# Products of a unit in four parts, earlier gathers of late rows and later layer-norm steps in a two-layer graph kernel on eight cores

**Profile.** The page is one execution under the profiler, slowest core; times in us unless marked ns, Lnnn a source line. Parts: engine busy times, 40 slices in busy tenths (PEclk is TensorE's granted clock), DMA queues, the critical chain, the costliest instruction groups (busy, mean ns, idle before and its releaser), DMA issues.

```text
span 370.2 us, 3913 instructions; the slowest of 8 cores (355.4 to 370.2 us)
## 1 busy us (share of the span) xinstructions
PE 236.7 (64%) x1368; PEld 115.8 (31%) x1368; DVE 183.5 (50%) x383; ACT 78.3 (21%) x138; POOL 131.5 (36%) x155
## 2 busy tenths in 40 slices
PE   1455545696648774969699595565361858279780
PEld 0012000352223342334243252334131425147450
DVE  1324332564550672193852918448951949093214
ACT  2242060533322433123333343000000000000000
POOL 4004724001770373032560335513572646411101
PEclk9995655597685997969989799695596687869995
DMA  7999999999999999999999999946598497904930
GB/s 205 318 305 337 329 334 336 338 345 309 328 335 324 331 330 328 334 336 341 308 328 333 338 335 314 318 158 189 160 272 293 113 281 218 307 4 118 323 130 28
DMA packets 29674, 101.91 MB, mean 275 GB/s; under 512 B 3986, under 2 KB 4242, under 8 KB 29650
## 3 DMA queue, kind: packets, MB, share of 16 engines
q0 software_dynamic: 15936, 57.02, 48.8%
q1 hardware_dynamic: 12178, 42.49, 34.6%
q10 hardware_dynamic: 1536, 2.10, 1.8%
HBM read 99.24 MB, written 0.26 MB: 269 GB/s over the span
## 4 chain that ended last, share of the span: by engine, by line
DMA 38%; another core or an unknown queue 25%; PE 17%; issue 8%; DVE 4%; POOL 3%; SPq 2%; ACT 1%; POOLq 0%; DVEq 0%
DMA own_ring<-adj_own 17%; DMA gathered_rows<-adj_part,list_of_quarters 14%; PE acc_groups L377 10%; DMA adj_late<-adj_own,list 7%; PE acc_own L368 4%; POOL gathered_rows L889 3%; DVE turned_rows L597 2%; PE acc_layer L453 1%; SPq L333 1%; PE end_z L427 1%; ACT x_own L532 1%; PE z L444 1%; PE acc_layer L465 1%; POOLq L170 0%
## 5 line engine op out<-in xcount | busy, mean ns | idle before, releaser
L889 POOL DMA_INDIRECT gathered_rows<-adj_part,list_of_quarters x96 | 92.2, 961 | 172.9 <-DVE turned_rows L597 97.7
L377 PE MATMUL acc_groups<-turned_rows,rhs_layer_by_run 128*64 128x256 f32 (+1 forms) x832 | 113.0, 426 | 37.4 <-DVE turned_rows L597 21.0
L597 DVE STREAM_TRANSPOSE turned_rows<-gathered_rows 128x1024 f32<-128x1024 f32 x96 | 114.6, 1224 | 31.6 <-DMA gathered_rows<-adj_part,list_of_quarters 18.1
L368 PE MATMUL acc_own<-own_ring,rhs_layer 128*64 128x512 f32 x256 | 81.7, 741 | 35.2 <-DMA own_ring<-adj_own 29.4
L532 ACT ACTIVATE x_own<-own_ring 128x1024 bf16<-128x1024 f32 x64 | 67.7, 1057 | 138.7 <-DMA own_ring<-adj_own 106.5
L377 PEld LDWEIGHTS acc_groups<-turned_rows,rhs_layer_by_run 128*64 128x64 f32 x832 | 69.8, 161 | 81.1 <-issue 42.9
L368 PEld LDWEIGHTS acc_own<-own_ring,rhs_layer 128*64 128x64 f32 x256 | 17.6, 156 | 74.3 <-DMA own_ring<-adj_own 42.1
L539 ACT ACTIVATE acc_sb<-acc_groups 128x256 f32<-128x256 f32 x6 | 2.3, 381 | 127.7 <-remote 93.3
L453 PE MATMUL acc_layer<-adj_late,hd_listed 128*64 128x512 f32 x48 | 14.2, 660 | 14.0 <-DMA adj_late<-adj_own,list 11.4
L923 POOL TENSOR_TENSOR powered<-to_power,minus_half 128x4 f32<-128x4 f32 (+1 forms) x8 | 9.6, 1199 | 25.4 <-DVE to_power L738 25.3
L912 POOL DMA_INDIRECT adj_late<-adj_own,list x12 | 11.8, 985 | 17.7 <-PE acc_layer L453 13.9
(11 more groups left out here) (96 smaller groups left out, 123.5 us busy)
## 6 DMA issues: line engine op xcount, KB each, us to landing
own_ring<-adj_own SPq DMA_DIRECT2D x64, 512.0 KB
own_ring<-adj_own_own SPq DMA_DIRECT2D x8, 512.0 KB
rhs_layer_by_run<-rhs_layer ACTq DMA_DIRECT2D x32, 64.0 KB
gathered_rows<-adj_part,list_of_quarters POOLq DMA_INDIRECT x96
turned_rows<-u_tiles SPq DMA_DIRECT2D x2, 512.0 KB, 17.5
turned_rows<-x_tiles SPq DMA_DIRECT2D x2, 512.0 KB, 18.5
turned_rows<-u_tiles SPq DMA_DIRECT2D x1, 768.0 KB, 8.5
turned_rows<-x_tiles SPq DMA_DIRECT2D x1, 768.0 KB, 10.9
```

The lines of the kernel that those rows point to most:

```text
L368: last = nc.tensor.matmul(acc_own[half * D:(half + 1) * D, :], rhs0[:, t, :], own_tile(t)[:, half * HALF:(half + 1) * HALF], start=(t == 0 ...
L377: last = nc.tensor.matmul(acc_groups[g % 2][half * D:(half + 1) * D, rows], rhs0_by_run[:, NB * e + i, :], turned[:, u % TURN_SLOTS, QUART ...
L597: nc.vector.transpose(turned[:, u % TURN_SLOTS, :, Q * q:Q * (q + 1)], ring[:, m % RING, :].rearrange("p (b j) -> p b j", j=Q)).then_inc(t ...
L889: nc.gpsimd.indirect_dma_start(out=ring[:, m % RING, :], out_offset=None, in_=rows, in_offset=bass.IndirectOffsetOnAxis(ap=idx_quarter[:, ...
```

**Timings so far.**

| | before |
|---|---|
| time, median of 3 runs | 374.4 us (374.23, 374.4 and 384.31) |
| profiled execution | 372.07 us, span of its slowest core 370.2 us |
| TensorE matmul busy | 236.7 us (64%) |
| VectorE busy | 183.5 us (50%) |
| GpSimd busy | 131.5 us (36%) |
| DMA | 101.91 MB, mean 275 GB/s |
| last listed batch turned (L597), last product of the last unit (L377) | about 336 us, 344 us |

**Task.**

```python
keep = (u >= 0.1)                                  # x, u: 8192 x 64
x1 = layernorm(x + adj @ (x * keep / 0.9))         # adj: 8192 x 8192, sparse
a = adj + eye(N)
degree = a.sum(axis=1)
d = where(isinf(degree ** -0.5), 0, degree ** -0.5)
h = x1 @ W + b
x2 = layernorm(x1 + relu(d[:, None] * a * d[None, :] @ h))
```

**Modification.** The products of a unit are issued in four parts, with other items of TensorE between them; `unit_done` now counts parts. Among the own tiles the parts stand behind 4 batches in turn, later behind every second batch. The gathers of late rows go 4 or 2 batches ahead of the end of their group, where they went 1 or 4 behind it. Fold, layer norm and late products of a group stand further behind it. The count of the last list block comes one batch sooner, its reading and closing later. The own rows' layer norm, the load of `adj_own_own` and the check for extra tiles are placed anew, as is the order at the end.

```diff
--- before.py
+++ after.py
@@ -31,10 +31,17 @@
 CLOSED_TILES = [2, 4, 6, 8, 10]
 PART = 4
 FIRST_BATCH_AT = 10
-EXTRAS_AT_BATCH = 84
-FINISH_MIXED = (1, 4, 5, 6, 7)
-FINISH_ALONE = (4, 6, 7, 8, 14)
-OWN_FINISH_FROM = (60, 76)
+EXTRAS_AT_BATCH = 74
+UNIT_PARTS = 4
+PARTS_AT_MIXED = (0, 1, 2, 3)
+PARTS_AT_ALONE = (0, 2, 4, 6)
+PARTS_AT_LAST = (0, 1, 2, 3)
+FINISH_MIXED = (-4, 5, 6, 7, 9)
+FINISH_ALONE = (-2, 7, 9, 10, 12)
+FINISH_LAST_BUT_ONE = (-2, 5, 6, 7, 11)
+OWN_FINISH_FROM = (60, 68)
+LAST_BLOCK_AT = {"count": 54, "place": 56, "onehots": 57, "read list": 61, "close": 63}
+OWN_LATE_AT = (90, 90, 92, 92, 94, 94, 96, 96)
 
 fp32 = mybir.dt.float32
 int32, bf16 = mybir.dt.int32, mybir.dt.bfloat16
@@ -70,8 +77,16 @@
         steps += [[("read list", i)], [("expand", i), ("close", i)]]
         if i == 0:
             steps = [[item for step in steps for item in step] + [("gather", m) for m in range(RING)]]
+        if i == len(LIST_BLOCKS) - 1:
+            break
         for n, step in enumerate(steps):
             at_time(LIST_FROM[i + 1] + n, step)
+    after_batch[LAST_BLOCK_AT["count"]] += [("list", i), ("count", i)]
+    after_batch[LAST_BLOCK_AT["place"]].append(("place", i))
+    for k in range(parts):
+        after_batch[LAST_BLOCK_AT["onehots"] + k] += [("onehots", i, k), ("enter", i, k)]
+    after_batch[LAST_BLOCK_AT["read list"]] += [("read list", i), ("expand", i)]
+    after_batch[LAST_BLOCK_AT["close"]].append(("close", i))
     for own, pieces in MASK_AFTER.items():
         after_own[own] += [("mask", i) for i in pieces]
     for own, e in QUARTERED_AFTER.items():
@@ -80,16 +95,20 @@
     after_batch[mixed].append(("evict own",))
     for half, at in enumerate(OWN_FINISH_FROM):
         after_batch[at].append(("fold", "own", half))
-        after_batch[at + 1] += [("absorb", "own", half), ("powers", "own", half)]
-        after_batch[at + 2].append(("normalise", "own", half))
+        after_batch[at + 2] += [("absorb", "own", half), ("powers", "own", half)]
+        after_batch[at + 3].append(("normalise", "own", half))
 
     for g in range(SURE_GROUPS):
         last = BATCHES * PARTS * (g + 1) - 1
         for e in range(PARTS):
+            at = last - BATCHES * (PARTS - 1 - e)
+            spread = PARTS_AT_MIXED if at < mixed else PARTS_AT_ALONE if at < batches - 3 * BATCHES else PARTS_AT_LAST
             if (g, e) != (SURE_GROUPS - 1, PARTS - 1):
-                after_batch[last - BATCHES * (PARTS - 1 - e)].insert(0, ("unit", PARTS * g + e))
+                for k in range(UNIT_PARTS):
+                    after_batch[at + spread[k]].insert(0, ("unit", PARTS * g + e, k))
         late_gathers = [("gather late", g, s) for s in range(GROUP_TILES)]
-        gather, fold, absorb, normalise, late = FINISH_MIXED if last < mixed else FINISH_ALONE
+        gather, fold, absorb, normalise, late = (
+            FINISH_MIXED if last < mixed else FINISH_ALONE if g < SURE_GROUPS - 2 else FINISH_LAST_BUT_ONE)
         after_batch[max(last - RING, 0)].append(("gather x", g))
         if g < SURE_GROUPS - 1:
             after_batch[last + gather] += late_gathers
@@ -99,7 +118,7 @@
             for s in range(GROUP_TILES):
                 after_batch[min(last + late + s, batches - 2)].append(("late", g, s))
         else:
-            after_batch[batches - 1] += late_gathers
+            after_batch[batches - 3] += late_gathers
 
     plan = [("mask", 0)]
 
@@ -125,9 +144,9 @@
         if m >= batches - BATCHES and (m - (batches - BATCHES)) % QUARTERS == 0 and m > batches - BATCHES:
             plan.append(("part of unit", last_unit, (m - (batches - BATCHES)) // QUARTERS - 1))
     own_late = [("late own", t) for t in range(own_tiles)]
-    plan += [("evict", last_group)] + own_late[:2] + [("fold", "group", last_group)] + own_late[2:own_tiles - 2]
+    plan += [("evict", last_group)] + own_late[:1] + [("fold", "group", last_group)] + own_late[1:own_tiles - 4]
     plan += [("absorb", "group", last_group), ("powers", "group", last_group), ("normalise", "group", last_group)]
-    plan += [("late", last_group, s) for s in range(GROUP_TILES)] + own_late[own_tiles - 2:]
+    plan += [("late", last_group, s) for s in range(GROUP_TILES)] + own_late[own_tiles - 4:]
     return plan
 
 
@@ -344,8 +363,10 @@
             sp.wait_ge(sized, KT)
             sp.dma_start(x1_own[:], x_own).then_inc(x_own_in, 16)
 
-            sp.wait_ge(unit_done, PARTS * SURE_GROUPS - 1)
+            after_extras = next(item for item in plan[plan.index(("extras",)):] if item[0] == "unit")
+            sp.wait_ge(unit_done, UNIT_PARTS * after_extras[1] + after_extras[2] + 1)
             for t in range(OT):
+                sp.wait_ge(transposed, OWN_LATE_AT[t])
                 load_own(KT + t, adj_own_own[:, t, :])
 
             for part in range(2):
@@ -369,10 +390,10 @@
                                             own_tile(t)[:, half * HALF:(half + 1) * HALF], start=(t == 0), stop=(t == KT - 1))
                 last.then_inc(own_done, 1)
 
-            def products_of(u, rows):
+            def products_of(u, rows, of_part):
 
                 g, e = divmod(u, PARTS)
-                for i in range(NB):
+                for i in of_part:
                     half, (r, j) = i % 2, divmod(i, RUN)
                     last = nc.tensor.matmul(acc_groups[g % 2][half * D:(half + 1) * D, rows], rhs0_by_run[:, NB * e + i, :],
                                             turned[:, u % TURN_SLOTS, QUARTERS * j + r, rows],
@@ -380,22 +401,24 @@
                                             stop=(e == PARTS - 1 and i >= NB - 2 and rows.stop == GROUP))
                 return last
 
-            def unit(u):
+            def unit(u, k):
 
                 g, e = divmod(u, PARTS)
-                if g == 0:
-
-                    pe.wait_ge(quartered[e], 16 * QUARTERS * QUARTERS)
-                pe.wait_ge(transposed, BATCHES * (u + 1))
-                if e == 0 and g >= 2:
-
-                    pe.wait_ge(evicted, g - 1)
-                products_of(u, slice(0, GROUP)).then_inc(unit_done, 1)
+                if k == 0:
+                    if g == 0:
+
+                        pe.wait_ge(quartered[e], 16 * QUARTERS * QUARTERS)
+                    pe.wait_ge(transposed, BATCHES * (u + 1))
+                    if e == 0 and g >= 2:
+
+                        pe.wait_ge(evicted, g - 1)
+                size = NB // UNIT_PARTS
+                products_of(u, slice(0, GROUP), range(size * k, size * (k + 1))).then_inc(unit_done, 1)
 
             def part_of_unit(u, s):
 
                 pe.wait_ge(transposed, BATCHES * u + QUARTERS * (s + 1))
-                products_of(u, slice(s * P, (s + 1) * P)).then_inc(unit_done, 1)
+                products_of(u, slice(s * P, (s + 1) * P), range(NB)).then_inc(unit_done, 1)
 
             def count(i):
 
@@ -532,7 +555,8 @@
                 nc.scalar.activation(spare, own_tile(t), ACT.Abs, accum_out=sizes[:, t:t + 1]).then_inc(sized, 1)
 
             def evict(g):
-                act.wait_ge(unit_done, PARTS * (g + 1) + (g == SURE_GROUPS - 1))
+                last_unit = PARTS * (g + 1) - 1
+                act.wait_ge(unit_done, UNIT_PARTS * last_unit + (GROUP_TILES if g == SURE_GROUPS - 1 else UNIT_PARTS))
                 if g >= 2:
 
                     act.wait_ge(folded, finish_index("group", g - 2) + 1)
@@ -593,7 +617,7 @@
                 dve.wait_ge(gathered[m % RING], 16 * (m // RING + 1))
                 if q == 0 and u >= TURN_SLOTS:
 
-                    dve.wait_ge(unit_done, u - TURN_SLOTS + 1)
+                    dve.wait_ge(unit_done, UNIT_PARTS * (u - TURN_SLOTS + 1))
                 nc.vector.transpose(turned[:, u % TURN_SLOTS, :, Q * q:Q * (q + 1)], ring[:, m % RING, :].rearrange("p (b j) -> p b j", j=Q)
                                     ).then_inc(transposed, 1)
```

**Estimate beforehand.** DMA was taken to bound the kernel up to about 230 us, then VectorE and TensorE taking turns. Some 14 us from waits and 1 to 2 us at the end gave 374.4 - 15 = 359 us, range 349 to 369 us.

**After the run.** Change in run time: -4.4%.

| | before | changed |
|---|---|---|
| time, median of 10 runs each | 375.49 us | 360.91 us |
| ratio | | 0.956, 95% interval 0.9514 to 0.9606 |
| profiled span, slowest core | 370.2 us | 358.6 us |
| matmul busy | 236.7 us | 230.2 us |
| VectorE busy | 183.5 us | 185.0 us |

Each experiment is compared with the kernel before on its own chip, as the kernel before took 375.5, 376.1 and 380.7 us on the three chips used.

A forecast was written before the change was run, and what follows sets the result against it.

The forecast's parts named there:

- The full DMA stage gives nothing: Up to about 230 us, DMA engines full at 0.98 of the time: what the change spreads or moves there gains nothing.
- The earlier count takes 9.9 us of waiting away: Behind the DMA-full stage: an earlier count of the last list block can remove VectorE's 9.9 us wait behind a unit.
- Later folds and norms take 21.6 us of group waits away, under half of which comes back: Behind 230 us: later folds and norms can remove 21.6 of VectorE's 32.6 us group-fold waits, only partly regained as time.
- a bit under half of 35.7 us: Of 35.7 us of removable VectorE waits (21.6, 9.9 and 4.2), some 14 us were counted as gain.
- A unit took 18 us where the granted clock was low: Unit from 265.6 to about 284 us, its length tied to low granted clock; another, from 288.49 us, took about 9.4 us.
- the rival: Last five units stay at low clock, 18 us each; waits move to turned-row slots; about 375 us. Chance within 2%: 0.15.
- 1 to 2 us at the end: At the kernel's end: earlier loads of the last tiles and late rows gain 1 to 2 us.

**Why the time came out as forecast, and where the reason was wrong.**

**The main cause.** The kernel went from 375.5 to 360.9 us (ratio 0.956) mainly because TensorE no longer runs a whole unit ahead of the count of the last list block, the product from which VectorE learns the places of the last listed rows. Before, TensorE waited until 235.2 us for late rows, then multiplied the whole of unit 6 until 244.8 us, while VectorE waited 9.9 us for the count; since VectorE turned no batch meanwhile, no ring slot came free and the DMA engines fell to 167 GB/s in the window from 240 to 250 us. Three parts of the change take this away together: late rows gathered ahead of the end of their group, units in four parts, and the last list block's items placed anew. With these three alone the kernel had a ratio of 0.9595 (0.951 to 0.968) to the kernel before; with everything of the change but these three, 0.9893 (0.9838 to 0.9948).

The traces divide it further. From the last batch of unit 6 turned to the last batch of unit 7 turned, median over the cores of a die of each core's own stretch:

| kernel | die 0 / 1, us |
|---|---|
| before | 31.2 / 32.3 |
| changed | 18.3 / 18.3 |
| changed, gathers of late rows put back | 18.4 / 18.4 |
| changed, units whole | 20.2 / 20.6 |
| changed, last list block put back | 23.8 / 23.9 |
| changed, these three put back | 29.0 / 28.9 |
| changed, folds and norms put back | 20.0 / 20.3 |
| before, with the three parts alone | 20.0 / 20.1 |

So it is the place of the count, and of the block's reading and closing, that matters most, and much more when the unit ahead of the count is whole: with a quarter of a unit ahead VectorE waits 2.8 us for the count, with a whole unit 9.1 us. The wait for late rows, 7.56 us in the kernel before, looks dearer than it is: unit 6 could not start before its last batch was turned at 234.0 us, and started at 236.95 us, so about 3 us of it count. That is the size of what is left between 29 and 31 or 32 us. The early gathers by themselves are not shown to give anything in this stretch. Folds and norms, of the groups and of the own rows, give some 2 us of it, which the time does not show.

**"The full DMA stage gives nothing": right.** The last product of an own tile came at 228 us and comes at 230 to 232 us. It is later by 2 to 4 us, and unit 6 is turned 2 to 7 us later; why was not settled. Late rows asked for earlier take bandwidth there, but with their gathers put back the last own product came no sooner (about 233 us, on another chip). Because of the delay, 13 to 14 us of shorter stretch are 8 to 11 us at unit 7.

**"The earlier count takes 9.9 us of waiting away": right**, and it was the largest single piece. With the last list block at its old batches again, its count behind one part of unit 6, 2.8 us of the wait returned and the ratio rose to 0.9747 (0.9678 to 0.9816).

**"Later folds and norms take 21.6 us of group waits away, under half of which comes back": wrong.** On the slowest core 15 of the 21.6 us are still there (25.7 us with the 10.7 us of the last group). With the folds and norms back at their old distances and all else changed, the time was 360.3 us beside 376.1 us of the kernel before on the same chip (0.958), and on the faster die the waits for folds were no longer than in the changed kernel (12.6 to 15.3 us beside 14.5 to 15.5 us; 20.7 to 22.9 us in the kernel before), so what fell there fell without later folds and norms. The diff had a reason in it: folds and norms are not all later. For group 3, the first whose last batch has no own tile beside it, the fold moved from 6 to 7 batches behind the group and the norm's start from 7 to 9; for group 4 they moved nearer, from 6 to 5 and from 7 to 6. The late products of both groups moved nearer too, from 14 to 12 and 11 batches. A batch is 1.2 us of turning, against a unit of 9 to 18 us. With two units of turned rows, VectorE would in any case meet TensorE again at the slot of the next unit; that is read from the kernel and was not tried. The discount, "a bit under half of 35.7 us", brought the sum near the truth by luck: 21.6 of the 35.7 us were a term that later folds and norms do not give.

**"A unit took 18 us where the granted clock was low": wrong reading.** It stood behind the discount and behind the rival. Windows of 2 us of the kernel before, core 1 (window, its length, then busy us and instructions of TensorE's matmuls, its weight loads, VectorE, ScalarE and GpSimd, then granted clock, DMA share and GB/s):

```profile
270.00:272.00 2.00, 2.00 (x22) 1.26 (x18) 2.00 (x3) 0.00 (x0) 1.73 (x2) 1.00 0.95 223
...
276.00:278.00 2.00, 0.00 (x0) 0.00 (x0) 0.00 (x0) 0.00 (x0) 1.73 (x2) 1.00 1.05 301
```

The granted clock was 0.50 (the lower level, 1.2 GHz) up to 268 us, but 1.00 (2.4 GHz) from 270 to 278 us, through the end of the unit's records (274.5 us) and into the gap behind them. On core 4, on the other die, the same unit had the same low clock until 268 us and was done in 9.2 us (264.0 to 273.2 us). The 18 us belong to a loss of one die's cores, told in the last section, and not to the clock.

**"1 to 2 us at the end": right in kind, up to 3 us.** From the last batch turned to the end it took 33.7 and 35.3 us on the two dies, and takes 32.3 and 32.0 us. With the old end and the three parts, TensorE waits 2.5 us for the last tiles, as it did 2.7 us in the kernel before; in the changed kernel it does not wait for them at all.

**The rival, that TensorE stays at the low clock and the waits only move: did not happen as a whole.** The window from 320 to 330 us has a granted clock of 0.91 where it had 0.53, but the mean clock of the slowest core was 0.790 and is 0.796. Part of the rival's point stands: most of the waits for folds stayed.

**Left open.** The price in time of the early gathers of late rows by themselves (365.8 us with them put back, but runs from 362.5 to 375.7 us), and how the time divides among the three parts: singly put back, they cost about 1.9% (list block), under 1% (units whole) and up to 2% (late gathers), where together they cost 3.3%. How the count's place and the block's closing share the 1.9% was not tried.

**What to carry to other kernels.**

When an in-order engine serves a short chain (a count, a list) and long blocks of bulk work, look at what stands ahead of the chain's item in its queue, and try moving the chain ahead of the bulk work before anything else is tuned: here the count cost VectorE 9.1 us of waiting behind a whole unit, 2.8 us behind a quarter, and nothing ahead of both. Cost a wait by what else its engine could have done: of 7.56 us for late rows some 3 us counted, as the next unit was not turned yet. A fold placed a batch or two later, 1 to 3 us against a unit of 9 to 18 us, gave nothing that could be measured. When a change has many distances, write each old and new value side by side before costing it.

**What the hardware showed that was not expected.**

In every profiled run one die's cores end 7 to 15 us after the other's, and most of it arises once unit 7 is turned, in the products of units 7 and 9. Core 1 of the kernel before has the last product of unit 7 started by 274.2 us, while the eviction that waits for it starts at 284.0 us. In the changed kernel unit 7 shows it again (records until 267.3 us, eviction at 276.9 us), and unit 9 shows it as holes between its products, on the same core:

```profile
297.03 1.20 issue
298.23 0.38 PE acc_groups L398
298.61 0.38 issue
298.99 0.38 PE acc_groups L398
299.37 1.08 issue
300.45 0.44 PE acc_groups L398 x2
300.88 1.75 issue
302.63 0.58 PE acc_groups L398
```

These are lines of the chain of waits (start, us, what; "issue" is time in which the engine waited for nothing that the profile shows). The products wait for no other engine or transfer in the profile, and still start only every 0.7 to 2.2 us until 309 us, in a window where the DMA engines are busy 0.99 of the time at 366 GB/s. On core 4 of the kernel before, on the other die, that eviction starts 0.4 us after the last product has started (272.8 and 273.2 us). Both kernels have the loss, of about 10 us, and on the die without it the kernel gained 11.3 us where the other gained 13.0, so the comparison stands; what causes it was not tried.

Spans and granted clock of the dies in the two profiled runs, before and then after:

```profile
die 0 (median of its cores): 369.2 us, clock 0.780
die 1 (median of its cores): 359.1 us, clock 0.784
```

```profile
die 0 (median of its cores): 356.2 us, clock 0.793
die 1 (median of its cores): 347.8 us, clock 0.792
```

The mean clock is nearly equal on both dies, and in the kernel before the granted clock of core 1 was 1.00 from 270 to 278 us, in the midst of the loss, so it is not the clock that parts them.

The Trainium skill, page "Perfetto Trace Analysis", section "Tensor Engine Instruction (MATMUL, LD_WEIGHTS)", says that the end of a matmul in a profile is an estimate, worked out from the instruction's size and a delay of SBUF, and not observed. The trace agrees, for here it is off by some 10 us: unit 7's records end by 274.5 us in the kernel before while ScalarE, which waits for its semaphore, starts only at 284.0 us, and in the changed kernel ScalarE and VectorE, both waiting for that unit, start at 276.88 and 276.95 us where its records end by 267.3 us. So where it matters the end of TensorE's work is read from whoever waits for it.
